# Filter stage of a decoder layer: 16-channel chunks, results written by ScalarE straight to their place

## The edit

`FC` goes from 8 to 16, so there are 16 chunks of 16 channels, and `M.value` and `M.filtered` have runs of 16 floats. A chunk's `toep` is loaded and used in two halves of `TC` = 8 channels; the two buffers of `toep` are now the halves w = 0 and 1 of every chunk (so each half is reloaded for the next chunk as soon as its 8 matmuls are done), while `window` and PSUM still alternate by chunk. PSUM is used in full (2 x 16 channels x 128 columns). The staging tile and its DMAs are gone: ACT copies each piece (32 partitions, 512 elements) from PSUM into `M.filtered` itself, 12 ACTIVATEs per chunk. SP now issues the four window copies of a chunk ahead of that chunk's `toep` loads.

```diff
-FC = 8
+FC = 16
+TC = FC // 2
...
-        toep = sb("toep", [REACH, 2, NFIR, QUART, FC])
+        toep = sb("toep", [REACH, 2, NFIR, QUART, TC])
         window = sb("window", [REACH, 2, NQ, B, FC])
-        stage = sb("filter_out", [REACH, 2, NQ, B, FC])
...
             def load(j, u):
-                chunk = bass.ds(2 * j + u, 1)
-                sp.wait_ge(fir_done[u], j)
-                sp.dma_start(toep[SHORT:REACH, u, 0:2, :, :]...).then_inc(toep_in[u], 16)
-                sp.dma_start(toep[:, u, 2, :, :]...).then_inc(toep_in[u], 16)
+                n = 2 * j + u
+                for w in range(2):
+                    sp.wait_ge(half_done[w], n)
+                    block_of = bass.ds(2 * n + w, 1)
+                    sp.dma_start(toep[SHORT:REACH, w, 0:2, :, :]...).then_inc(toep_in[w], 16)
+                    sp.dma_start(toep[:, w, 2, :, :]...).then_inc(toep_in[w], 16)
+
+            def load_window(j, u):
+                n = 2 * j + u
+                chunk = bass.ds(n, 1)
+                if not is_first(j):
+                    sp.wait_ge(half_done[1], n - 1)
                 for q in range(NQ):
...
-            pair_loop(sp, NFC, load)
+            load_window(0, 0)
+            load(0, 0)
+            load_window(0, 1)
+            load(0, 1)
+            with sp.Fori(1, NFC // 2) as j:
+                for u in range(2):
+                    load_window(j, u)
+                    load(j, u)
...
             def filters(j, u):
-                pe.wait_ge(toep_in[u], 32 * (j + 1))
+                n = 2 * j + u
                 pe.wait_ge(window_in[u], 16 * NQ * (j + 1))
-                pe.wait_ge(fir_kept[u], j)
-                for c in range(FC):
-                    mm = pe.matmul(psum[0:NFIR * QUART, u, c, :], ...)
-                mm.then_inc(fir_done[u], 1)
+                pe.wait_ge(fir_kept[u], PIECES * j)
+                for w in range(2):
+                    pe.wait_ge(toep_in[w], 32 * (n + 1))
+                    for c in range(TC):
+                        mm = pe.matmul(psum[0:NFIR * QUART, u, TC * w + c, :], ...)
+                    mm.then_inc(half_done[w], 1)
...
             def keep(j, u):
-                act.wait_ge(fir_done[u], j + 1)
-                act.wait_ge(fir_stored[u], 16 * NQ * NFIR * j)
-                act.activation(stage[:, u, :, :, :]..., psum[0:NFIR * QUART, u, :, :]..., ACT.Copy).then_inc(fir_kept[u], 1)
-            def store(j, u):
...
-                        act.dma_start(M.filtered[q * QUART:(q + 1) * QUART, f, chunk, :, :]..., stage[f * QUART:(f + 1) * QUART, u, q, :, :]...)
-            staged_pair_loop(act, NFC, (store, 1), (keep, 0))
-            for u in range(2):
-                act.wait_ge(fir_stored[u], 16 * NQ * NFIR * (NFC // 2))
+                n = 2 * j + u
+                act.wait_ge(half_done[1], n + 1)
+                for q in range(NQ):
+                    for f in range(NFIR):
+                        act.activation(M.filtered[q * QUART:(q + 1) * QUART, f, bass.ds(n, 1), :, :].rearrange("p k b c -> p (k b) c"),
+                                       psum[f * QUART:(f + 1) * QUART, u, :, q * B:(q + 1) * B].rearrange("p c b -> p b c"),
+                                       ACT.Copy).then_inc(fir_kept[u], 1)
+            pair_loop(act, NFC, keep)
```

More of the change, by code:

```diff
@@ L582, in invert_and_filter @@
         prod = sb("products", [128, 2, 2, (CB - 1) * (CB - 1)])
[L583 removed]
+        toep = sb("toep", [REACH, 2, NFIR, QUART, TC])
         window = sb("window", [REACH, 2, NQ, B, FC])
[L585 removed]
         psum = ctx.enter_context(nc.psum_tensor("fir_psum", [128, 2, FC, NQ * B], fp32))
         SHORT = HALF - 16
+        PIECES = NFIR * NQ
         nd_in = sem("nd_in")
@@ L594, in invert_and_filter @@
         blank = sem("window_blank")
-        toep_in = [sem(f"toep_in{u}") for u in range(2)]
+        toep_in = [sem(f"toep_in{w}") for w in range(2)]
         window_in = [sem(f"window_in{u}") for u in range(2)]
-        fir_done = [sem(f"fir_done{u}") for u in range(2)]
+        half_done = [sem(f"fir_half_done{w}") for w in range(2)]
         fir_kept = [sem(f"fir_kept{u}") for u in range(2)]
-        fir_stored = [sem(f"fir_stored{u}") for u in range(2)]
         block = ctx.enter_context(nc.Block())
@@ L607, in load @@
             def load(j, u):
-                chunk = bass.ds(2 * j + u, 1)
-                sp.wait_ge(fir_done[u], j)
[L610 to L613, removed]
+                n = 2 * j + u
+                for w in range(2):
+                    sp.wait_ge(half_done[w], n)
+                    block_of = bass.ds(2 * n + w, 1)
+                    sp.dma_start(toep[SHORT:REACH, w, 0:2, :, :].rearrange("p f t c -> p (f t c)"),
+                                 M.fir_dram[block_of, SHORT:REACH, 0:2 * QUART * TC].rearrange("k p n -> p (k n)")).then_inc(toep_in[w], 16)
+                    sp.dma_start(toep[:, w, 2, :, :].rearrange("p t c -> p (t c)"),
+                                 M.fir_dram[block_of, :, 2 * QUART * TC:3 * QUART * TC].rearrange("k p n -> p (k n)")).then_inc(toep_in[w], 16)
+            def load_window(j, u):
[3 more added lines that the diff above has]
+                    sp.wait_ge(half_done[1], n - 1)
                 for q in range(NQ):
@@ L633, in filters @@
             def filters(j, u):
-                pe.wait_ge(toep_in[u], 32 * (j + 1))
+                n = 2 * j + u
                 pe.wait_ge(window_in[u], 16 * NQ * (j + 1))
-                pe.wait_ge(fir_kept[u], j)
-                for c in range(FC):
-                    mm = pe.matmul(psum[0:NFIR * QUART, u, c, :], toep[:, u, :, :, c].rearrange("p f t -> p (f t)"),
-                                   window[:, u, :, :, c].rearrange("p q b -> p (q b)"), start=True, stop=True)
-                mm.then_inc(fir_done[u], 1)
+                pe.wait_ge(fir_kept[u], PIECES * j)
+                for w in range(2):
+                    pe.wait_ge(toep_in[w], 32 * (n + 1))
+                    for c in range(TC):
+                        mm = pe.matmul(psum[0:NFIR * QUART, u, TC * w + c, :], toep[:, w, :, :, c].rearrange("p f t -> p (f t)"),
+                                       window[:, u, :, :, TC * w + c].rearrange("p q b -> p (q b)"), start=True, stop=True)
+                    mm.then_inc(half_done[w], 1)
             pair_loop(pe, NFC, filters)
@@ L2149 @@
                     fir[p, i, t, :] = f[name][:, taps - 1 - (t + HALF - p)]
-    fir = fir.reshape(REACH, len(FIRS) * QUART, NFC, FC).transpose(2, 0, 1, 3).reshape(NFC, REACH, len(FIRS) * QUART * FC)
+    fir = fir.reshape(REACH, len(FIRS) * QUART, 2 * NFC, TC).transpose(2, 0, 1, 3).reshape(2 * NFC, REACH, len(FIRS) * QUART * TC)
     stat_scale = np.array([[1 / DV], [1 / DV], [1 / DV], [1.0]] * (H * NP), np.float32)
```

7 lines of the change are left out of this document (removed).

## The computation

```python
def _dwconv(x, w):                      # w: (256 channels, K taps)
    K = w.shape[1]
    xt = jnp.pad(jnp.transpose(x, (0, 2, 1)), ((0, 0), (0, 0), (K - 1, 0)))
    y = jax.lax.conv_general_dilated(xt, w[:, None, :], (1,), 'VALID', ..., feature_group_count=w.shape[0])
    return jnp.transpose(y, (0, 2, 1))
paths = jnp.stack([_dwconv(v, fir_s), _dwconv(v, fir_m), _dwconv(v, fir_l), delta_path, v], axis=3)
```

## The kernel as it stood

| what | value |
|---|---|
| median of the runs | 2427.41 us |
| profiled execution, its own time | 2426.61 us |
| its span | 2424.9 us |
| PE / DVE / ACT / POOL busy | 1728.1 / 1219.4 / 536.6 / 712.8 us |
| filter matmuls L639 | 512 records, 128.3 us |
| copies out of PSUM L650 | 32 ACTIVATEs, 32.6 us |
| result DMAs L658 | 384 of 32 KB each, issued by ACT |

### One profiled run, no edit

How to read it: one execution, slowest core, us unless ns; L and a number is a source line. 1 busy time by engine, 2 the same in 40 slices (tenths; PEclk the granted TensorE clock), 3 DMA queues, 4 the chain that set the end, 5 groups by cost and what they waited for, 6 DMA issues and landing times. The chain is left out here.

```text
span 2424.9 us, 32039 instructions
## 1 busy us (share of the span) xinstructions
PE 1728.1 (71%) x9852; PEld 1419.9 (59%) x9853; DVE 1219.4 (50%) x2621; ACT 536.6 (22%) x1181; POOL 712.8 (29%) x559
## 2 busy tenths in 40 slices
PE   5666644443687777777866078888887979999971
PEld 3444533443686776766766067777776546666640
DVE  5556588000467677677776146566655412222255
ACT  3222101111132222322222012222212112222212
POOL 4456500000234445345444022222221540000056
PEclk9766655555587787877877589999987999999995
DMA  4244043333200100101000731111110322111134
GB/s 127 69 105 104 26 131 98 96 99 110 58 20 20 39 19 22 37 19 37 22 19 18 257 128 31 31 36 39 31 30 30 106 79 61 56 56 56 56 100 140
DMA packets 199310, 158.87 MB, mean 66 GB/s; under 512 B 60288, under 2 KB 183776, under 8 KB 198368
## 3 DMA queue, kind: packets, MB, share of 16 engines
q1 hardware_dynamic: 125696, 89.80, 13.4%
q10 hardware_dynamic: 67424, 51.71, 7.1%
q0 software_dynamic: 6144, 16.79, 2.2%
HBM read 87.96 MB, written 48.23 MB: 56 GB/s over the span
## 5 line engine op out<-in xcount | busy, mean ns | idle before, releaser
L639 PE MATMUL fir_psum<-window,toep 96*96 96x128 f32 x512 | 128.3, 419 | 161.6 <-ACT filter_out L650 142.2
L639 PEld LDWEIGHTS fir_psum<-window,toep 96*96 96x96 f32 x512 | 117.3, 257 | 172.6 <-issue 168.8
L1996 POOL DMA_INDIRECT gathered<-outs,row_of_token x64 | 62.4, 975 | 367.7 <-POOLq L133 349.2
L1938 DVE TENSOR_TENSOR hidden<-unit_psum,gate 128x352 f32<-128x352 f32 x72 | 37.8, 524 | 213.3 <-ACT gate L1913 213.3
L1084 POOL TENSOR_TENSOR inv_tile<-inv_packed,blockdiag 128x512 f32<-128x512 f32 x32 | 43.6, 1362 | 335.6 <-DMA inv_packed<-inv 309.3
L1254 PE MATMUL attend_psum<-ctxT_tile,w_src 128*128 128x128 f32 x512 | 89.9, 349 | 60.7 <-ACT x_tile L1354 60.7
L938 DVE TENSOR_TENSOR gram_off<-mix_psum,off 128x512 f32<-128x512 f32 x32 | 21.8, 681 | 210.9 <-PE mix_psum L804 210.9
L1254 PEld LDWEIGHTS attend_psum<-ctxT_tile,w_src 128*128 128x128 f32 x512 | 85.2, 260 | 63.2 <-issue 61.7
L1893 PE MATMUL unit_psum<-wd,hiddenT 128*128 (+1 forms) x432 | 111.9, 395 | 10.8 <-issue 10.1
L349 PE MATMUL proj_psum<-xT_block,wqkv 128*128 128x512 f32 x192 | 99.9, 675 | 25.4 <-DMA xT_block<-in_xT 22.0
L480 DVE SCALAR_TENSOR_TENSOR conv_acc<-proj_psum,conv_taps,conv_acc 128x508 f32<-128x508 f32 (+1 forms) x144 | 96.1, 734 | 41.0 <-ACT conv_acc L404 41.0
(11 more groups left out here) (285 smaller groups left out, 4454.8 us busy)
## 6 DMA issues: line engine op xcount, KB each, us to landing
filtered<-filter_out ACTq DMA_DIRECT2D x384, 32.0 KB, 1.8
gate_part<-in_gw1s SPq DMA_DIRECT2D x8, 1280.0 KB, 10.8
rows<-zero_row ACTq DMA_DIRECT2D x9, 1024.0 KB, 10.8
unit_rows<-rows SPq DMA_DIRECT2D x72, 128.0 KB, 2.3
outs<-unit_out ACTq DMA_DIRECT2D x72, 128.0 KB, 2.5
ctxT_tile<-in_ctxT SPq DMA_DIRECT2D x32, 256.0 KB, 3.5
toep<-in_fir SPq DMA_DIRECT2D x64, 96.0 KB, 2.2
window<-value SPq DMA_DIRECT2D x64, 96.0 KB, 2.2
```

The lines of the kernel that those rows point to most:

```text
L639: mm = pe.matmul(psum[0:NFIR * QUART, u, c, :], toep[:, u, :, :, c].rearrange("p f t -> p (f t)"), window[:, u, :, :, c].rearrange("p q b ...
L1938: dve.tensor_tensor(hid[:, u, :], psum[:, u, UP, 0:EH], gate[:, u, :], ALU.mult).then_inc(hid_done[u], 1)
L1996: pool.indirect_dma_start(out=got[:, b % NBUF, i, :], out_offset=None, in_=M.outs_dram[:, :], in_offset=bass.IndirectOffsetOnAxis(ap=M.pla ...
```

## Measured

Change in run time: -7.1%.

| | before | changed |
|---|---|---|
| median of the runs | 2428.06 us (2418.09 to 2431.09) | 2255.78 us (2247.58 to 2263.22) |
| ratio | | 0.9293, 95% interval 0.9265 to 0.932 |
| span of the profiled execution | 2424.9 us | 2261.5 us |
| from SP's first load of the stage to the next stage's first instruction | 307.7 us | 139.2 us |
| that first instruction (L790, now L799) | 617.51 us | 449.40 us |

The kernel became 172 us faster by the medians. The next stage's first instruction was forecast at 456.9 us and came at 449.4.

A forecast was written before the change was run, and what follows sets the result against it. The filter stage was taken as bound by ACT's DMA issuing. Start 321.3, matmuls 128.5 and the end put L790 at 456.9 instead of 617.5, 160.6 us less: 2267 us, range 2240 to 2288.

The forecast's parts named there:

- Case A: Filter stage: PE at half clock is the bound, 8.03 us per chunk, 2267 us in all; chance 0.55.
- What bounds before: Filter stage before: bound by ACT issuing 12 result DMAs at 0.645 us each, one turn 9.08 us.
- Start: Start of the filter stage: PE's first matmul between 320.0 and 321.9 us, taken as 321.3, after POOL's longer clearing.
- Matmuls: Filter matmuls on PE: 8.03 us per chunk, 128.5 us for all, with nothing added for the wider moving stride.
- ACT: ACT's 12 copies per chunk: 6.1 us, or 7.2 without overlap, hidden beside PE's 8.03 except behind the last chunk.
- What sets the turn: Filter stage turn: PE's 8.03 us per chunk, with ACT's 6.1 to 7.2 us hidden beside the next chunk's matmuls.
- The new wait on SP: Reload of `toep` half 0 for the next chunk: 3.05 us, 1.0 us to spare, so no wait.
- rival C: Filter stage: `toep` loads come late, turns of 8.6 to 9.2 us give 2276 to 2285 us; chance 0.18.
- End: End of the filter stage: PE ends at 449.8, ACT at 455.9, L790 starts at 456.9 us; storing the inverses hidden.
- Clock: Filter stage: PE's granted clock stays at 0.50 in the likeliest case.
- B: Filter stage: PE's clock rises; at full clock ACT sets the turn, 2239 us, otherwise some 2250; chance 0.22.
- Other stages: Stages that read and write runs of 16 floats instead of 8: 3 us gain or loss possible, taken as zero.

The follow-up runs named there:

- experiments 9 and 10: Kernel before with one part alone: direct copies, chunks of 8 (stage 168.9 us); chunks of 16 with staging tile and DMAs, last 8 inverse steps omitted (186.2 us).
- Experiments 2, 3 and 4: Changed kernel with contiguous filter matmul operands: both (stage 134.7 us), the moving one alone (137.1 us), the weights alone (139.8 us); changed kernel 139.2 us.

## Review

### Why the prediction was right, and where its numbers were off

The likeliest case was 2267 us, the measured median is 2255.8, inside 2240 to 2288. Case A was right in what it freed and in the clock, but what bounds the new stage is neither engine alone. PE's error, 0.7 us per chunk too much, was in part made good by ACT's, 1.2 us too little, without which the turn would have been PE's 7.32 us or less and not 7.5; that part is luck.

- **What bounds before.** Right. Both parts that free ACT's queue, each alone, gave 121.5 and 138.8 us (experiments 9 and 10), and 0.645 us per DMA issued, whatever its size, is confirmed by the 64 KB ones.
- **Start.** Forecast 321.3 us, measured 321.15; POOL's clearing took 3.51 us for at most 3.6. The stage began 0.4 us later in this execution (310.18 for 309.79), so counted from its first load PE was 0.5 us early.
- **Matmuls.** The term was mis-sized: 8.03 us per chunk against 7.32, a turn of 7.5. Two faults: I took a pair of short bursts with its pause (8.02 us) as the price of a long one, though the earlier trace rows had the same 32 records in 7.75, and I set the unknown stride to zero with a bound on the dear side only. The wider stride was cheaper (0.217 us per record against 0.231). A bound below nothing belonged to the range. The Trainium skill, in SBUF — State Buffer (section "Door 1: The DMA port swizzle"), has it that an access pays when it goes to a new line of 16 bytes. Both strides do so each time, and yet they differ by 0.014 us per record here, so the rule leaves out a part of the price.
- **ACT.** Mis-sized the other way: 6.1 us forecast, 7.31 measured. The step that failed is the overlap of 0.1 us, taken from copies whose partitions stay. The bound of 7.2 us was 0.1 too low, since a signal adds 0.01 us to each piece.
- **What sets the turn.** I compared PE's and ACT's time singly and let the larger rule. With two PSUM halves it is the round that counts: PE + ACT + handover, over two. By the measured terms that is (7.32 + 7.31 + 0.36) / 2 = 7.5, more than either. With my own terms it would have been (8.03 + 6.1 + 0.4) / 2 = 7.3, below PE's 8.03, so leaving the round out did no harm to the forecast.
- **The new wait on SP.** Right in its mechanism, too wide in its margin. SP ended the window copies at 429.90 (427.37 + 2.53) and half 0 was done about then; L612 followed at 430.14. Landings had a median of 2.0 us (at most 3.0). The forecast had 1.0 us to spare in a turn of 8.03; with the shorter turns measured, half 0 of `toep` landed 0.5 to 1.0 us ahead of its use in every second chunk and 0.04 to 0.3 us ahead in the others. Two loads held PE up, in the second and third chunk, by 0.3 and some 0.5 us, in place of rival C's 0.6 us and more in every turn.
- **End.** L799 came 7.5 us earlier than forecast: 8.4 from the matmuls (16 chunks in 120.1 us, 7.50 each, instead of 8.03), less 1.2 for ACT's last chunk, plus 0.3 at the barrier. The inverses were stored in ACT's cover, as said: issued at 434.73, landed 6 us later.
- **Clock.** It stayed at 0.50 although PE was busy 98% of the time. For B I had weighed the filters' own bursts above the attention stage's stream; that was the right row. Experiments 2, 3 and 4 show what differs: the moving operand's stride. The Trainium skill, in TensorE: Matmul & The Clock Gate (section "Why this matters for your kernels"), has it that matmuls kept busy without a break bring the full clock. This case doesn't agree: 98% busy stayed at 0.50, and with moving columns in a row the mean was 0.67 and 0.77 though PE was busy for less of the time. A row alone isn't enough either, since the mixing stretch of the earlier trace rows reads 64 moving columns in a row (L820) and was at 0.50 with PE busy all the time. What else decides isn't shown.
- **Other stages.** Taken at zero, and no effect of the runs of 16 can be seen: with runs of 8 (before, and direct copies with chunks of 8) the mixing stage took 733.0 and 731.5 us, with runs of 16 between 727.1 and 735.8. In the profiled execution of the changed kernel the attention stage was 7.0 us longer than in that of before, and the mixing stage 2.4 shorter; in its second profile the attention stage took 524.0 us. So the change isn't needed to explain that difference. It also says where the rest of the gap to 2267 lies: the stage gives 7.5 of the 11.2 us, and the remaining 3.7 are within what executions differ by.

### What to carry to other kernels

An engine that only issues DMAs looks idle in the busy time: count its issues (0.645 us each here, for 32 KB and for 64 KB) and ask whether the same engine could move the data itself. With two buffers between two engines, the turn is the largest of three numbers: either engine's own pace, and half of the round (both engines' times from first input to last result, with the handovers). And a later stage whose program is the same took 524 to 544 us in different executions, a spread larger than a small change can save. So a stage's gain is read in the stage and the kernel's gain in the whole.

### What the runs showed of the hardware

- Two ACTIVATE copies in a row overlap by 0.09 to 0.10 us when both use the same partitions, and not at all when the read or the written partitions change: 0.28 against 0.38 us for 256 elements, 0.61 us for 512.
- float32 matmuls with 96 columns of weights and 128 moving columns at half clock: a record every 0.231 us with a moving stride of 8 floats, 0.217 with 16 (one run with 8; the kernel before has the same 7.75 us for 32 records).
- In the same stream of matmuls (one run each), the mean granted clock was 0.50 with a moving stride of 8 or 16 floats, and 0.67 (weights strided) or 0.77 (weights contiguous) with moving columns in a row, though PE was then busy for less of the time (106.9 and 81.9 of 118 us).
